# Two shared blocks moved between the experts' tiles, empty slots left out of the gather, and earlier loads

## The chip, the cores and the metric

The kernel runs on all eight cores of one Trainium2 chip. Every core runs the same program on its own two sequences of 2048 tokens (4096 tokens of width 1024); the cores exchange nothing. The time of a run is that of the slowest core, in microseconds (us).

## The reference

One layer of an attention block and a mixture-of-experts block, each with a layer norm before and behind it and a residual.

```
x = x + layernorm(attention(layernorm(x)))        # softmax(q k^T / 32), then weights^T-times-v
x = x + layernorm(ffn(layernorm(x)))
ffn(t) = sum over the token's experts e of c[t,e] * (silu(t W1[e]) * (t W3[e])) W2[e]     # routed
         + (silu(t Ws1) * (t Ws3)) Ws2                                                      # shared
```

There are 16 experts with an inner width of 512; a gate takes 4 of them for each token. The shared part has an inner width of 1024 and sees every token.

## The kernel before, in words

The program has four stages: the first norm and the value projection of the first sequence; the two attention sequences; the routing of the tokens to experts; and the feed-forward part with the closing norm. The change touches the first stage in one place and the feed-forward part in the rest.

**The units.** The feed-forward part is a list of units of 256 rows each, in the order of UNITS. Seven units of kind A apply the shared part to token blocks 0 to 6; ScalarE takes their results out of PSUM and SyncE stores them to accd in DRAM (store_z). They run while the routing is still being worked out. Then come 79 units of kind R, the routed tiles: 256 slots of one expert each (RT = 79, the largest number that 4096 tokens by 4 experts can need; whole tiles at the end, and a part of each expert's last tile, can be empty). Last come nine units of kind B, the shared part for blocks 7 to 15, whose results stay in PSUM.

**A routed tile.** POOL issues what it needs, in one order written out by hand: the gathers of W1, W3 and W2 from bf16 copies in DRAM (load_w, L536; for a tile with the same expert as the tile before, the index FAR is out of bounds and nothing is moved), the gather of two times 128 rows of 2112 bytes from xn2d, three tiles ahead (gather_x, L546), and the accumulating scatter of the two results into accd (add_rows, L567). There is one buffer for each weight and a ring of three for the rows. TensorE turns the rows (L726), multiplies by W1 and W3 (hidden, L824) and, one unit later, by W2 (down, L846). VectorE forms the slot weights (L1345) and the products (muls, L1357), and evicts one half of the result (L1367); ScalarE evicts the other (L1052).

Empty slots have a row of their own: lidx, the list by which gather_x reads, sends each to token row 0, and sidx, by which the scatter writes, sends each to a dump row behind the 4096 tokens.

**The tail.** 32 row tiles of 128 tokens are finished in the order COMB. For each, SyncE loads its sums from accd into a ring of eight (load_acc, L438) and its residual x1 into a ring of eight (load_x1, L433). For a block of kind B VectorE adds the PSUM result (L1378). Then come VectorE's statistics (L1103 to L1105), the root on ScalarE, the inverse on VectorE (L1110, L1111), the norm on ScalarE (L1065), the addition of x1 on POOL (L606; VectorE does the last two, L1487) and the store on SyncE (L458). The result is written over x1 in its buffer, so the load of residual c+8 waits until output c has landed. All of this goes through SyncE's one queue, in order: out(c), acc(c+8), x1(c+8), out(c+1), and so on.

**The start.** The x tiles of the first sequence go through four buffers (XS0). VectorE works through them in order: statistics of tile g+4, then the norm of tile g (L1124). POOL issues the load of Wq (L484) once nine tiles are normed.

Of the kernel before, what the change touches and what calls it, by code (L numbers as in the profile page):

```python
# [15 lines left out]
P = 128  # L16
# [15 lines left out]
FAR = 4096  # L32
DUMP = NTOK

# [8 lines left out]
UNITS = [("A", k) for k in range(NA)] + [("R", i) for i in range(RT)] + [("B", k) for k in range(NA, NBLK)]  # L43
NU = len(UNITS)
FIRST_B = NA + RT
HALVES = [1 if kind == "R" else 2 for kind, _ in UNITS]
H0 = [sum(HALVES[:n]) for n in range(NU)]

PAIRS = []
for _n in range(FIRST_B, NU + 1):  # L50
    if _n > FIRST_B:
        PAIRS.append((_n, UNITS[_n - 1][1], "B"))
    if _n - FIRST_B < NA:
        PAIRS.append((_n, _n - FIRST_B, "A"))
COMB = [2 * blk + q for _, blk, _ in PAIRS for q in range(2)]


def roots_at(p):

    turn, _, kind = PAIRS[p]  # L60
    return (turn, 2) if kind == "B" else (turn + 1, 1)


def norm_at(p):

    return roots_at(p + 1) if p + 1 < len(PAIRS) else (NU, 3)
# [31 lines left out]
def build():  # L98
# [26 lines left out]
    with contextlib.ExitStack() as ctx:  # L125
# [17 lines left out]
        lnb = sb("lnb", 10 * 12, F32)  # L143
        lnm = sb("lnm", 10 * 4, F32)
# [24 lines left out]
        d_x0, d_x1 = ring("d_x0", 4), ring("d_x1", 2)  # L169
# [3 lines left out]
        d_y, d_x1l, d_acc, d_out = ring("d_y", 4), ring("d_x1l", 8), ring("d_acc", 8), ring("d_out", 8)  # L173
# [8 lines left out]
        v_lmax, v_sm, v_ek, v_mm, v_p1, v_pos, v_I, v_idx = [sem("v_" + n) for n in ("lmax", "sm", "ek", "mm", "p1", "pos", "I", "idx")]  # L182
        v_sidx, v_cw, v_mul, v_y, v_z, v_stc, v_mc, v_o = [sem("v_" + n) for n in ("sidx", "cw", "mul", "y", "z", "stc", "mc", "o")]
# [12 lines left out]
        XS0 = RA[:, 12288:16384]  # L196
# [56 lines left out]
        I2 = [RGb[:, i * 8 * NI:(i + 1) * 8 * NI] for i in range(4)]  # L253
# [8 lines left out]
        lidx = XNBf[:, 704:704 + NI].bitcast(I32)  # L262
# [13 lines left out]
        x1l = [RG[:, i * 1024:(i + 1) * 1024] for i in range(8)]  # L276
# [34 lines left out]
        def xs(gti):  # L311
            if gti < TT:
                return XS0[:, (gti % 4) * D:(gti % 4 + 1) * D]
            return XS[:, (gti % 2) * D:(gti % 2 + 1) * D]

        def xs_landed(eng, gti):
            if gti < TT:
                eng.wait_ge(d_x0[gti % 4], 16 * (gti // 4 + 1))
            else:
                eng.wait_ge(d_x1[gti % 2], 16 * ((gti - TT) // 2 + 1))  # L320

        def y_evicted(eng, n, q, dh):

            kind, i = UNITS[n]
            if kind == "A":
                eng.wait_ge(s_y, 4 * n + 2 * q + dh + 1)
            elif kind == "R" and dh == 0:
                eng.wait_ge(s_y, 4 * NA + 2 * i + q + 1)
            elif kind == "R":
                eng.wait_ge(v_y, 2 * i + q + 1)  # L330
            else:
                eng.wait_ge(v_z, 4 * (n - FIRST_B) + 2 * q + dh + 1)
# [6 lines left out]

        def y_free(eng, n, q):  # L340

            kind, i = UNITS[n]
            if n >= 2 and UNITS[n - 2][0] == "A":
                eng.wait_ge(d_y[(2 * n + q) % 4], 16 * (n // 2))
            elif n >= 2:
                eng.wait_ge(d_add[q], 16 * (i - 1))
# [7 lines left out]
        def _(q):  # L354
            for gti in range(TT):
# [4 lines left out]
                if gti >= 4:  # L360
                    q.wait_ge(v_n1, gti - 3)
                q.dma_start(out=xs(gti), in_=rows(x_in, gti)).then_inc(d_x0[gti % 4], 16)
# [52 lines left out]
            def store_z(n):  # L415
                for h in range(2):
                    m = 2 * n + h
                    q.wait_ge(s_y, 4 * n + 2 * h + 2)
                    q.dma_start(out=rows(accd, 2 * UNITS[n][1] + h), in_=Y[m % 4]).then_inc(d_y[m % 4], 16)
# [10 lines left out]
            def load_x1(c):  # L430
                if c >= 8:
                    q.wait_ge(d_out[c % 8], 16 * (c // 8))
                q.dma_start(out=x1l[c % 8], in_=rows(x1d, COMB[c])).then_inc(d_x1l[c % 8], 16)  # L433

            def load_acc(c):
                if c >= 8:
                    q.wait_ge(g_o, c - 7)
                q.dma_start(out=acc[c % 8], in_=rows(accd, COMB[c])).then_inc(d_acc[c % 8], 16)  # L438

            q.wait_ge(v_sidx, 1)  # L440
            for c in range(8):
                load_x1(c)
# [6 lines left out]
            for pair, (n, blk, kind) in enumerate(PAIRS):  # L449
# [3 lines left out]
                for c in (2 * pair, 2 * pair + 1):  # L453
# [8 lines left out]
            for i in range(8):  # L462
                q.wait_ge(d_out[i], 16 * NT // 8)

        @block.gpsimd
        def _(g):
# [16 lines left out]
            g.wait_ge(v_n1, 9)  # L483
# [56 lines left out]
            def gather_x(n):  # L540
                i = UNITS[n][1]
                g.wait_ge(t_x, 2 * (n - 3) + 2)
                if i >= 3:
                    g.wait_ge(v_cw, 2 * (i - 2))
# [9 lines left out]
            def add_rows(i, h):  # L554

                n = NA + i
                if i == 0 and h == 0:
                    g.wait_ge(v_sidx, 1)
# [6 lines left out]
                g.wait_ge(v_y, 2 * i + h + 1)  # L565
                g.wait_ge(s_y, 4 * NA + 2 * i + h + 1)
                g.indirect_dma_start(out=accd, out_offset=bass.IndirectOffsetOnAxis(ap=col(sidx, 2 * i + h), axis=0),  # L567
                                     in_=Y[(2 * n + h) % 4], in_offset=None, bounds_check=last_a, oob_is_err=True,
# [3 lines left out]
            g.wait_ge(v_idx, 1)  # L572
# [11 lines left out]
            for i in range(RT):  # L584
                n = NA + i
                if i + 1 < RT:
                    g.wait_ge(t_h1, 2 * (H0[n] + 1))
                    load_w(W1, wb1, i + 1, d_w1)
                if i + 3 < RT:
                    gather_x(n + 3)  # L590
                if i >= 1:
                    g.wait_ge(t_y, 4 * n)
                    load_w(W2, wb2, i, d_w2)
                    add_rows(i - 1, 0)
                if i + 1 < RT:
                    g.wait_ge(t_h3, 2 * (H0[n] + 1))
                    load_w(W3, wb3, i + 1, d_w3)
                if i >= 1:
# [4 lines left out]
            def add_x1(c):  # L603
                g.wait_ge(s_nrm, c + 1)
                g.wait_ge(d_x1l[c % 8], 16 * (c // 8 + 1))
                g.tensor_tensor(out=x1l[c % 8], in0=acc[c % 8], in1=x1l[c % 8], op=ALU.add).then_inc(g_o, 1)  # L606
# [306 lines left out]
        def _(s):  # L913
# [89 lines left out]
            for gti in range(4):  # L1003
                sd(gti % 2, (v_st1, gti + 1), s_sd1)
            for gti in range(TT):
                take_xnT(gti)
                if gti + 4 < TT:
                    sd(gti % 2, (v_st1, gti + 5), s_sd1)
# [32 lines left out]
            def take_y(n):  # L1041
                kind, i = UNITS[n]
                for q in range(2):
                    m = 2 * n + q
                    for dh in range(2 if kind == "A" else 1):
                        s.wait_ge(t_y, 4 * n + 2 * q + dh + 1)
                        y_free(s, n, q)
                        if kind == "A":
                            s.copy(Y[m % 4][:, dh * 512:(dh + 1) * 512], bank(y_bank(n, q, dh))).then_inc(s_y, 1)
                        else:  # L1050
                            s.wait_ge(v_cw, 2 * i + q + 1)
                            s.activation(Y[m % 4][:, 0:512], bank(y_bank(n, q, 0)), AF.Identity, bias=0.0,  # L1052
                                         scale=col(wslot, 2 * i + q)).then_inc(s_y, 1)

            def combined(n, half):

                for p in range(len(PAIRS)):
                    c = 2 * p
                    if roots_at(p) == (n, half):
                        sd(6 + c % 4, (v_stc, c + 2), s_sdc, 2)  # L1060
                for p in range(len(PAIRS)):
                    if norm_at(p) == (n, half):
                        for c in (2 * p, 2 * p + 1):
                            s.wait_ge(v_mc, c + 1)
                            s.activation(acc[c % 8], acc[c % 8], AF.Identity, bias=mrstd(6 + c % 4),  # L1065
                                         scale=rstd(6 + c % 4)).then_inc(s_nrm, 1)
# [32 lines left out]
        def _(v):  # L1099
# [223 lines left out]
            def lists():  # L1323
# [4 lines left out]
                own.after(v.scalar_tensor_tensor(out=tokf, in0=hi, scalar=float(P), in1=lof, op0=ALU.mult, op1=ALU.add))  # L1328
                v.tensor_scalar(out=lidx, in0=tokf, scalar1=float(-P), scalar2=0.0, op0=ALU.add, op1=ALU.max).then_inc(v_idx, 1)
# [30 lines left out]
            def take_y(n):  # L1360
                i = UNITS[n][1]
                for q in range(2):
                    m = 2 * n + q
                    v.wait_ge(t_y, 4 * n + 2 * q + 2)
                    y_free(v, n, q)
# [153 lines left out]
```

## Time and profile before

| what | value |
|---|---|
| median of 3 runs | 2377.55 us (2359.74 to 2539.78) |
| the profiled execution | 2374.46 us |
| its span, first to last instruction, on the slowest core (core 0) | 2372.9 us |
| spans of the eight cores | 2321.3 to 2372.9 us |
| PE busy | 2139.2 us, 90% |
| routed tiles on core 0, end of the first to end of the last | 1124.8 to 2145.2 us |

A profile is one execution. The span leaves out the 1.6 us around the first and last instruction. Busy shares are means over stages that differ much, so the stages are read apart: the stretch of the start, that of the routed tiles, and the tail from about 2145 us on. A granted clock of 1.00 means 2.4 GHz for TensorE, and a mean below it that part of the stretch ran at 1.2 GHz. All rows are of core 0.

### The profile page before, as it was taken

How to read it: one execution, taken by the hardware profiler on the slowest of the kernel's cores; microseconds unless marked ns; L12 is line 12 of the kernel's file. 1: busy time of each engine (PE TensorE's matmuls, PEld its weight loads, DVE VectorE, ACT ScalarE, POOL GpSimd, SP SyncE). 2: the span in 40 equal slices, each digit the busy share in tenths (PEclk: the TensorE clock that was granted, in tenths of full speed). 3: DMA queues.
4: the chain of work that ended last, by engine and by line, in shares of the span. 5: the costliest groups of instructions: out<-in, count | busy, mean ns of one | idle time of the engine just before them, and what ended most of it. 6: DMA issues, size and time to landing. Idle time of an engine off the chain costs nothing.

```text
span 2372.9 us, 42104 instructions; the slowest of 8 cores (2321.3 to 2372.9 us)
## 1 busy us (share of the span) xinstructions
PE 2139.2 (90%) x14866; PEld 1393.8 (59%) x14866; DVE 900.1 (38%) x2100; ACT 830.0 (35%) x1150; POOL 791.9 (33%) x691
## 2 busy tenths in 40 slices
PE   5899988999998997998888989898899999898986
PEld 2444444554444555665666766666676766666764
DVE  6512467743245455662222222222222222223544
ACT  1233334422223443222333333333333333333653
POOL 0000001100001110002666656666566666651442
PEclk9899999999999998999999999999999999999998
DMA  7685569874545779605999988888888898986886
GB/s 165 135 189 67 76 149 213 209 126 86 98 80 131 213 178 126 131 36 203 175 208 197 168 175 180 168 181 185 176 161 182 145 162 177 113 128 144 254 263 212
DMA packets 119644, 377.76 MB, mean 159 GB/s; under 512 B 42896, under 2 KB 43024, under 8 KB 110608
## 3 DMA queue, kind: packets, MB, share of 16 engines
q0 software_dynamic: 73120, 238.93, 57.9%
q1 hardware_dynamic: 46320, 136.15, 17.5%
q8 instruction: 124, 2.03, 0.4%
q14 instruction: 80, 0.66, 0.1%
HBM read 493.15 MB, written 193.20 MB: 289 GB/s over the span
## 4 chain that ended last, share of the span: by engine, by line
PE 51%; DMA 27%; issue 7%; DVE 7%; POOL 4%; ACT 1%; SPq 1%; another core or an unknown queue 0%; DVEq 0%; POOLq 0%; ACTq 0%
PE PS L824 15%; DMA RA<-wb,XNB 10%; PE PS L846 10%; PE PS L672 9%; DMA accd<-RA,XNB 5%; PE PS L655 5%; DMA out<-RG 4%; PE PS L689 4%; PE PS L638 3%; DMA x1d<-RG 2%; DMA RG<-x 2%; POOL RA L536 2%; DMA RA<-x 2%; PE PS L726 2%; PE PS L709 2%
## 5 line engine op out<-in xcount | busy, mean ns | idle before, releaser
L824 PE MATMUL PS<-XS,RA 128*128 128x256 bf16 x5056 | 594.4, 277 | 53.6 <-DMA RA<-wb,XNB 47.2
L824 PEld LDWEIGHTS PS<-XS,RA 128*128 128x128 bf16 x5056 | 495.5, 99 | 120.1 <-issue 57.9
L846 PE MATMUL PS<-RA 128*128 128x512 bf16 x1264 | 299.2, 392 | 49.9 <-DMA RA<-wb,XNB 49.3
L1367 DVE TENSOR_SCALAR RA<-PS,RV 128x512 f32<-128x512 f32 x158 | 118.6, 751 | 551.3 <-PE PS L846 348.4
L975 ACT COPY XS<-PS 128x1024 bf16<-128x1024 bf16 x190 | 192.2, 1011 | 386.6 <-PE PS L726 366.2
L536 POOL DMA_INDIRECT RA<-wb,XNB x237 | 242.1, 1021 | 253.3 <-PE PS L824 113.5
L567 POOL DMA_INDIRECT accd<-RA,XNB x158 | 254.3, 1610 | 112.2 <-issue 60.0
L1357 DVE TENSOR_TENSOR RA<-RA,PS 128x512 bf16<-128x512 f32 x222 | 150.4, 687 | 354.8 <-PE PS L824 326.4
L846 PEld LDWEIGHTS PS<-RA 128*128 128x128 bf16 x1264 | 125.0, 100 | 198.6 <-issue 74.7
L824 PE MATMUL PS<-XS,RX 128*128 128x256 bf16 x2048 | 237.0, 277 | 1.3 <-DVE RA L1357 1.3
L1039 ACT ACTIVATE RA<-PS 128x512 f32<-128x512 f32 x222 | 130.8, 597 | 279.5 <-PE PS L824 276.3
L689 PE MATMUL PS<-RV,RA 128*128 128x512 bf16 x1024 | 226.3, 379 | 0.0
L672 PE MATMUL PS<-RX,RG 128*128 128x512 bf16 x1024 | 221.3, 379 | 2.1 <-ACT RG L942 2.1
L824 PEld LDWEIGHTS PS<-XS,RX 128*128 128x128 bf16 x2048 | 202.3, 99 | 28.8 <-issue 2.0
L546 POOL DMA_INDIRECT RT<-xn2d,XNB x158 | 159.4, 1009 | 134.3 <-issue 127.6
L496 POOL DMA_DIRECT2D wb<-w x48 | 23.8, 496 | 516.6 <-PE PS L672 213.8
L672 PEld LDWEIGHTS PS<-RX,RG 128*128 128x128 bf16 x1024 | 100.1, 98 | 123.4 <-issue 3.2
L689 PEld LDWEIGHTS PS<-RV,RA 128*128 128x128 bf16 x1024 | 98.1, 98 | 120.3 <-issue 6.1
L1052 ACT ACTIVATE RA<-PS,RV 128x512 f32<-128x512 f32 x158 | 108.6, 687 | 168.8 <-PE PS L846 99.1
L1148 DVE TENSOR_REDUCE smx<-PS 128x1 f32<-128x2048 f32 x32 | 73.3, 2292 | 222.2 <-PE PS L672 222.2
L526 POOL CAST RG<-RG 128x1024 bf16<-128x1024 f32 x32 | 33.4, 1042 | 329.8 <-ACT RG L996 329.8
L638 PE MATMUL PS<-RT,RX 128*128 128x512 bf16 x512 | 119.2, 392 | 18.4 <-ACT RX L927 17.8
(178 smaller groups left out, 2028.0 us busy)
## 6 DMA issues: line engine op xcount, KB each, us to landing
wb<-w POOLq DMA_DIRECT2D x48, 1024.0 KB, 11.9
RG<-x SPq DMA_DIRECT2D x32, 512.0 KB, 7.3
x1d<-RG SPq DMA_DIRECT2D x32, 512.0 KB, 7.2
RG<-x1d SPq DMA_DIRECT2D x32, 512.0 KB, 5.1
RV<-accd SPq DMA_DIRECT2D x32, 512.0 KB, 7.0
out<-RG SPq DMA_DIRECT2D x32, 512.0 KB, 5.5
accd<-XNB SPq DMA_DIRECT2D x20, 512.0 KB, 7.6
RA<-x SPq DMA_DIRECT2D x16, 512.0 KB, 5.3
```

The costliest lines, as they stand in the source:

```text
L536: g.indirect_dma_start(out=dst, out_offset=None, in_=src, in_offset=bass.IndirectOffsetOnAxis(ap=col(widx, i), axis=0), bounds_check=last_ ...
L546: g.indirect_dma_start(out=Xw[n % 3][:, h * ROW:(h + 1) * ROW], out_offset=None, in_=xn2d, in_offset=bass.IndirectOffsetOnAxis(ap=col(lidx ...
L567: g.indirect_dma_start(out=accd, out_offset=bass.IndirectOffsetOnAxis(ap=col(sidx, 2 * i + h), axis=0), in_=Y[(2 * n + h) % 4], in_offset= ...
L638: ins = t.matmul(bank(2 * (gti % 2) + eh), xnT[:, dt * S + tile * P:dt * S + (tile + 1) * P], WvT[:, eh * 4096 + dt * 512:eh * 4096 + (dt ...
L655: ins = t.matmul(bank(4 + k % 2), M[:, dt * D + j * P:dt * D + (j + 1) * P], xnT[:, dt * S + cc * CH:dt * S + (cc + 1) * CH], start=(dt == ...
L672: ins = t.matmul(bank(4 * (qb % 2) + kc), GT[:, dt * S + qb * P:dt * S + (qb + 1) * P], xnT[:, dt * S + kc * CH:dt * S + (kc + 1) * CH], s ...
L689: ins = t.matmul(bank(2 * (kb % 2) + dh), Ab[:, qc * S + kb * P:qc * S + (kb + 1) * P], V[:, qc * D + dh * 512:qc * D + (dh + 1) * 512], s ...
L824: ins = t.matmul(bank((0 if first else 2) + j)[:, (gp % 2) * 256:(gp % 2 + 1) * 256], W[:, c0:c0 + P], XT[n % 2][:, a * 256:(a + 1) * 256] ...
L846: ins = t.matmul(bank(y_bank(n, q, dh)), ab[n % 2][:, a * 256 + q * P:a * 256 + (q + 1) * P], W[:, a * D + dh * 512:a * D + (dh + 1) * 512 ...
L975: s.copy(blocks(XT[n % 2], DS)[:, :, q * P:(q + 1) * P], blocks(bankb(7), DS)).then_inc(s_xT, 1)
L1039: s.activation(silu[hh % 2][:, j * 512:(j + 1) * 512], bank(j), AF.Silu).then_inc(s_silu, 1)
L1357: v.tensor_tensor(out=ab[n % 2][:, hf * 1024 + j * 512:hf * 1024 + (j + 1) * 512], in0=silu[hh % 2][:, j * 512:(j + 1) * 512], in1=bank(2 ...
```

## The change

- UNITS gets a new kind, C: two shared units, blocks 7 and 8, behind routed tiles 26 and 52. Seven units of kind B are left. The result of a C unit stays on chip (ZC, in columns of RA and RG) and is added to the row's sums in the tail by VectorE, 128x1024 at a time.
- gather_x reads by sidx. A dump row lies beyond the bound of xn2d, so nothing is moved for an empty slot. lidx is gone, and the first gathers wait for sidx, which VectorE finishes a little later (L1335) than it did lidx (L1329).
- The ring of x1 residuals has six buffers instead of eight (two gave way to ZC). Five of the loads are issued among the A units, the sixth where all eight were issued before. So 26 loads are left that wait for an output, where there were 24.
- The start has eight x buffers; ScalarE computes roots only two tiles ahead, and Wq is loaded after ten normed tiles.
- In the tail the first turn takes stored blocks 0 and 1, the second B with blocks 2 and 3, and each later turn one B and one stored block (4, 5, 6, then 7 and 8 of kind C). VectorE takes the early ones ahead of the products of the turn's shared unit.

```diff
+NC = 2
+C_AFTER = {RT // 3 * (k + 1): NA + k for k in range(NC)}
+UNITS = [("A", k) for k in range(NA)]
+for _i in range(RT):
+    UNITS.append(("R", _i))
+    if _i in C_AFTER:
+        UNITS.append(("C", C_AFTER[_i]))
+FIRST_B = len(UNITS)
+UNITS += [("B", k) for k in range(NA + NC, NBLK)]
...
-        d_x0, d_x1 = ring("d_x0", 4), ring("d_x1", 2)
+        d_x0, d_x1 = ring("d_x0", 8), ring("d_x1", 2)
...
-        XS0 = RA[:, 12288:16384]
+        XS0 = [RA[:, c:c + D] for c in (*range(0, 4096, D), *range(12288, 16384, D))]
...
-        x1l = [RG[:, i * 1024:(i + 1) * 1024] for i in range(8)]
+        x1l = [RG[:, i * 1024:(i + 1) * 1024] for i in range(NX1)]
+        ZC = {NA: RA[:, 14336:16384], NA + 1: RG[:, 6144:8192]}
...
-                if gti >= 4:
-                    q.wait_ge(v_n1, gti - 3)
+                if gti >= 8:
+                    q.wait_ge(v_n1, gti - 7)
...
+            def load_x1(c):
+                if c >= NX1:
+                    q.wait_ge(d_out[c % NX1], 16 * (c // NX1))
+                q.dma_start(out=x1l[c % NX1], in_=rows(x1d, COMB[c])).then_inc(d_x1l[c % NX1], 16)
...
                 if n == 2:
                     store_scores(1)
+                    q.wait_ge(t_gm, NT)
+                    q.wait_ge(t_gt, NT)
+                    for k in range(2):
+                        q.wait_ge(d_x1s[k], 16 * (NT // 2))
+                    for c in range(NX1 - 1):
+                        load_x1(c)
...
             q.wait_ge(v_sidx, 1)
-            for c in range(8):
-                load_x1(c)
+            load_x1(NX1 - 1)
+            for n in range(NA, FIRST_B):
+                if UNITS[n][0] == "C":
+                    load_rows(n)
...
-                    q.dma_start(out=rows(out_t, COMB[c]), in_=x1l[c % 8]).then_inc(d_out[c % 8], 16)
+                    q.dma_start(out=rows(out_t, COMB[c]), in_=x1l[c % NX1]).then_inc(d_out[c % NX1], 16)
                     if c + 8 < NT:
                         load_acc(c + 8)
-                        load_x1(c + 8)
+                    if c + NX1 < NT:
+                        load_x1(c + NX1)
...
-            g.wait_ge(v_n1, 9)
+            g.wait_ge(v_n1, 10)
             g.dma_start(out=Wq_b, in_=Wq).then_inc(d_wq, 16)
...
-                                         in_offset=bass.IndirectOffsetOnAxis(ap=col(lidx, 2 * i + h), axis=0),
+                                         in_offset=bass.IndirectOffsetOnAxis(ap=col(sidx, 2 * i + h), axis=0),
...
-            g.wait_ge(v_idx, 1)
+            g.wait_ge(v_sidx, 1)
...
+                    if UNITS[n][0] == "C":
+                        v.tensor_copy(y_buf(n, q)[:, 512:1024], bank(y_bank(n, q, 1))).then_inc(v_y, 1)
+                        continue
...
+                    elif kind == "C":
+                        n = UNITS.index((kind, blk))
+                        v.wait_ge(s_y, SY[n, q, 0])
+                        v.wait_ge(v_y, VY[n, q, 1])
+                        v.tensor_tensor(out=a, in0=a, in1=ZC[blk][:, q * D:(q + 1) * D], op=ALU.add).then_inc(v_zc, 1)
...
             for n in range(FIRST_B, NU + 1):
...
+                for p in early:
+                    combine_first(p)
                 if n < NU:
                     muls(n, 0)
+                inverses(n, True)
+                for p in early:
+                    combine_rest(p)
```

TensorE's order around the first C unit, in the changed kernel (L765 turns rows, L863 with RX is the shared unit's hidden layer and with RA a routed tile's, L885 is the second layer):

```order
L863 MATMUL PS<-XS,RA 128x256 x32
L885 MATMUL PS<-RA 128x512 x16
L765 MATMUL PS<-identb,RT 128x128 x8
L863 MATMUL PS<-XS,RA 128x256 x32
L765 MATMUL PS<-identb,RT 128x128 x8
L863 MATMUL PS<-XS,RX 128x256 x32
L885 MATMUL PS<-RA 128x512 x16
L765 MATMUL PS<-identb,RT 128x128 x8
L863 MATMUL PS<-XS,RX 128x256 x96
L765 MATMUL PS<-identb,RT 128x128 x8
L863 MATMUL PS<-XS,RA 128x256 x32
L885 MATMUL PS<-RM,RA 128x512 x32
```

The C unit's hidden layer (32 and 96 matmuls) now stands between the hidden layers of routed tiles 26 and 27. Tile 26's second layer follows the first 32 of them, and the C unit's second layer (32 matmuls, RM) stands between the two halves of tile 27's hidden layer.

SyncE's queue near the end of the tail, before (L458 is out, L438 the sums, L433 the residual):

```order
L458 DMA out<-RG 128x1024 [waits g_o]
L438 DMA RV<-accd 128x1024 [waits g_o]
L433 DMA RG<-x1d 128x1024 [waits d_out6]
L458 DMA out<-RG 128x1024 [waits g_o]
L438 DMA RV<-accd 128x1024 [waits g_o]
L433 DMA RG<-x1d 128x1024 [waits d_out7]
L458 DMA out<-RG 128x1024 [waits g_o] x6
L458 DMA out<-RG 128x1024 [waits v_o] x2
```

and in the changed kernel (L496, L460, L454):

```order
L496 DMA out<-RG 128x1024 [waits g_o]
L460 DMA RV<-accd 128x1024 [waits g_o]
L454 DMA RG<-x1d 128x1024 [waits d_out5]
L496 DMA out<-RG 128x1024 [waits g_o]
L454 DMA RG<-x1d 128x1024 [waits d_out0]
L496 DMA out<-RG 128x1024 [waits g_o]
L454 DMA RG<-x1d 128x1024 [waits d_out1]
L496 DMA out<-RG 128x1024 [waits g_o] x4
L496 DMA out<-RG 128x1024 [waits v_o] x2
```

The residual load still stands right behind the output whose landing it waits for; two more such pairs are there, and six outputs are left behind the last of them instead of eight.

VectorE at the first turn of the tail, before:

```order
L1367 TENSOR_SCALAR RA<-PS,RV 128x512 [waits t_y,d_add1,v_cw]
L1357 TENSOR_TENSOR RA<-RA,PS 128x512 [waits t_h3,s_silu,t_y] x4
L1103 BN_STATS lnb<-RV 128x6 [waits d_acc0]
L1104 BN_STATS lnb<-RV 128x6
L1105 BN_AGGR lnm<-lnb 128x2 [waits v_own]
```

and in the changed kernel:

```order
L1406 TENSOR_SCALAR RA<-PS,RV 128x512 [waits t_y,d_add1,v_cw]
L1394 TENSOR_TENSOR RA<-RA,PS 128x512 [waits d_acc0,d_acc1,t_h3,s_silu,t_y]
L1394 TENSOR_TENSOR RA<-RA,PS 128x512 [waits t_h3,s_silu,t_y]
L1141 BN_STATS lnb<-RV 128x6
L1142 BN_STATS lnb<-RV 128x6
```

The wait for the first two sums moved ahead of the products (L1394) of the first shared unit.

## Rows read from the trace of the kernel before

**Rows 1.** The page: its first line, and TensorE's line of part 1.

```profile
span 2372.9 us, 42104 instructions; the slowest of 8 cores (2321.3 to 2372.9 us)
...
PE 2139.2 (90%) x14866; PEld 1393.8 (59%) x14866; DVE 900.1 (38%) x2100; ACT 830.0 (35%) x1150; POOL 791.9 (33%) x691
```

**Rows 2.** Timeline of the start: start us, length, engine, line, operation [idle before, releaser].

```profile
54.41 0.56 POOL L484 DMA_DIRECT2D RA<-Wq  x1 [48.50 <-DVE RG L1124]
...
76.38 0.69 DVE L1103 BATCH_NORM_STATS2 lnb<-RA 128x6 f32<-128x512 f32 x1 [10.71 <-DMA RA<-x]
```

**Rows 3.** Timeline where the routed tiles begin.

```profile
1084.46 0.25 DVE L1329 TENSOR_SCALAR XNB<-RV 128x158 int32<-128x158 f32 x1
...
1085.22 0.32 DVE L1335 SCALAR_TENSOR_TENSOR XNB<-RV 128x158 int32<-128x158 f32 x1
...
1096.65 4.21 SPq L433 DMA_DIRECT2D RG<-x1d  x8
...
1116.13 1.22 PE L824 MATMUL PS<-XS,RA 128*128 128x256 bf16 x5 [3.93 <-DMA RA<-wb,XNB]
```

**Rows 4.** Windows: stretch, length, busy by engine, PE clock, DMA share, GB/s.

```profile
1428.30:1451.00 22.70, 22.70 (x197) 17.49 (x195) 6.04 (x16) 9.19 (x12) 15.70 (x14) 1.00 0.75 127
1280.10:1306.80 26.70, 23.17 (x197) 17.42 (x195) 6.13 (x16) 9.19 (x12) 17.55 (x15) 1.00 0.99 243
1451.00:1478.80 27.80, 23.14 (x196) 17.39 (x194) 6.14 (x16) 9.19 (x12) 16.98 (x15) 1.00 0.99 229
1794.20:1823.40 29.20, 24.83 (x196) 18.29 (x194) 6.14 (x17) 9.19 (x12) 17.57 (x15) 0.94 0.92 222
...
1857.40:1870.60 13.20, 11.46 (x99) 8.61 (x97) 3.06 (x8) 4.60 (x6) 9.20 (x8) 1.00 0.91 154
1933.50:1949.10 15.60, 13.15 (x100) 9.06 (x97) 3.04 (x8) 4.59 (x6) 9.07 (x8) 0.89 1.00 138
2024.30:2109.40 85.10, 72.35 (x580) 52.72 (x578) 18.36 (x49) 27.56 (x36) 48.70 (x41) 0.96 0.99 119
2109.40:2145.20 35.80, 34.47 (x291) 26.17 (x289) 9.05 (x21) 13.78 (x18) 15.74 (x12) 1.00 0.60 101
```

**Rows 5.** Windows over the 15 pairs of tiles with a new expert: the sum's row.

```profile
sum 451.40, PE 370.17 PEld 270.30 DVE 91.63 ACT 137.85 POOL 262.70; mean PE 24.68 PEld 18.02 DVE 6.11 ACT 9.19 POOL 17.51
```

**Rows 6.** The chain of waits from 2145 to 2300 us, its shares by line.

```profile
by line: DMA out<-RG 62.8%; DMA accd<-RA,XNB 11.2%; issue 4.5%; DMA RV<-accd 4.3%; SPq L433 3.5%; PE PS L846 2.3%; PE PS L824 2.3%; SPq L412 2.1%; POOL RG L606 1.5%; DVE lnb L1103 1.3%; DVE lnb L1104 1.2%; POOL accd L567 1.0%; ACT RV L1065 
```

**Rows 7.** Waits of SyncE's queue, 2190 to 2345 us: total, times, longest.

```profile
SPq L432 <- DMA out<-RG: 111.0, 24, 6.0
SPq L455 <- POOL RG L606: 19.3, 1, 19.3
```

**Rows 8.** Timeline of SyncE's queue in the tail.

```profile
2162.90 5.14 SPq L438 DMA_DIRECT2D RV<-accd  x8
...
2190.10 0.34 SPq L458 DMA_DIRECT2D out<-RG  x1
...
2337.18 0.38 SPq L458 DMA_DIRECT2D out<-RG  x1
```

**Rows 9.** Timeline of VectorE at the end of the tail.

```profile
2363.67 4.50 DVE L1487 TENSOR_TENSOR RG<-RV,RG 128x1024 f32<-128x1024 f32 x2 [2.60 <-ACT RV L1065]
```

**Rows 10.** The page, part 6: DMA issues, KB each, median us to landing.

```profile
RG<-x1d SPq DMA_DIRECT2D x32, 512.0 KB, 5.1
...
out<-RG SPq DMA_DIRECT2D x32, 512.0 KB, 5.5
```

**Rows 11.** The chain of waits, 2300 to 2373 us: the last shared unit on TensorE.

```profile
2315.60 0.45 PE PS L726 x8
2316.04 13.97 PE PS L824 x128
2330.02 6.91 PE PS L846 x32
```

**Rows 12.** Windows: a stretch of the tail.

```profile
2210.00:2260.00 50.00, 50.00 (x398) 37.35 (x397) 28.08 (x67) 33.70 (x39) 22.78 (x10) 1.00 0.79 245
```

More of the change, by code:

```diff
@@ L32 @@
 FAR = 4096
+NX1 = 6
 DUMP = NTOK
@@ L252, in build @@
         o_ += 2 * NI
-        I2 = [RGb[:, i * 8 * NI:(i + 1) * 8 * NI] for i in range(4)]
+        I2 = [RGb[:, 16384 - (i + 1) * 8 * NI:16384 - i * 8 * NI] for i in range(4)]
         assert o_ <= 16384
@@ L338, in xg_landed, with y_buf @@
             eng.wait_ge((d_xg if routed else d_xs)[n % 3], 32 * len(turns))
+        def y_buf(n, q):
+            kind, i = UNITS[n]
+            if kind == "C":
+                return ZC[i][:, q * D:(q + 1) * D]
+            return Y[(2 * (n if kind == "A" else i) + q) % 4]
         def y_free(eng, n, q):
             kind, i = UNITS[n]
-            if n >= 2 and UNITS[n - 2][0] == "A":
+            if kind == "A" and n >= 2:
                 eng.wait_ge(d_y[(2 * n + q) % 4], 16 * (n // 2))
-            elif n >= 2:
+            elif kind == "R" and i < 2:
+                eng.wait_ge(d_y[(2 * i + q) % 4], 16 * len(range(i, NA, 2)))
+            elif kind == "R":
                 eng.wait_ge(d_add[q], 16 * (i - 1))
@@ L448, in _ @@
                 load_acc(c)
-            for pair, (n, blk, kind) in enumerate(PAIRS):
+            for pair, (n, _, _, _) in enumerate(PAIRS):
                 while loaded < min(n + 5, NU):
@@ L583, in _ @@
             gather_x(NA + 2)
-            for i in range(RT):
-                n = NA + i
-                if i + 1 < RT:
+            for n in range(NA, FIRST_B):
+                kind, i = UNITS[n]
+                routed = kind == "R"
+                if routed and i + 1 < RT:
                     g.wait_ge(t_h1, 2 * (H0[n] + 1))
                     load_w(W1, wb1, i + 1, d_w1)
-                if i + 3 < RT:
+                if UNITS[n + 3][0] == "R":
                     gather_x(n + 3)
-                if i >= 1:
-                    g.wait_ge(t_y, 4 * n)
+                if routed and i >= 1:
+                    g.wait_ge(t_y, 4 * (RU[i - 1] + 1))
                     load_w(W2, wb2, i, d_w2)
                     add_rows(i - 1, 0)
-                if i + 1 < RT:
+                if routed and i + 1 < RT:
                     g.wait_ge(t_h3, 2 * (H0[n] + 1))
                     load_w(W3, wb3, i + 1, d_w3)
-                if i >= 1:
+                if routed and i >= 1:
                     add_rows(i - 1, 1)
@@ L1002, in _ @@
             s.wait_ge(g_const, 1)
-            for gti in range(4):
+            for gti in range(2):
                 sd(gti % 2, (v_st1, gti + 1), s_sd1)
@@ new lines, in combine_rest @@
+            def combine_rest(p):
+                turn, blk, kind, _ = PAIRS[p]
+                for q in range(2):
+                    c = 2 * p + q
+                    if kind == "B":
+                        v.wait_ge(v_z, 4 * (turn - 1 - FIRST_B) + 2 * q + 2)
+                    elif kind == "C":
+                        v.wait_ge(v_zc, 2 * (blk - NA) + q + 1)
+                    if c >= 8:
+                        v.wait_ge(s_nrm, c - 7)
+                    stats(6 + c % 8, acc[c % 8], v_stc)
```

183 lines of the change are left out of this document (88 added, 95 removed).

## The prediction

> **What bounds the kernel now.** I read the page first: TensorE is busy 90% of a span of 2372.9 us on the slowest core [rows 1], so a gain is either less TensorE work or fewer of its waits, and the change removes no matrix work. Then come the three stretches that it touches, each in the view that shows its limit.
>
> At the start VectorE norms one x tile after another and sits idle once, 10.71 us, for a load of x; POOL had issued the load of Wq 22 us before that wait ended [rows 2].
>
> Among the routed tiles the windows show two regimes. A pair of tiles without a new expert takes 22.70 us, all of it busy TensorE, with the DMA engines at 0.75. A pair in which the expert changes takes 26.7 us or more at a share of 0.92 to 0.99 (the fastest and two others are shown) [rows 4]; there are 15 of them, 451.4 us in sum [rows 5]. A third case is odd: near the end six tiles take 85.1 us at a share of 0.99, although only 119 GB/s move; the three tiles behind them take 35.8 us at 0.60 [rows 4]. Whole empty tiles stand last, and gathers run three tiles ahead: I take the six for the stretch in which only empty slots are gathered, all from token row 0, and the three for the one in which nothing is gathered any more. So an empty slot keeps an engine much longer than its bytes would: 119 GB/s fill the engines here, and 243 GB/s move in the fastest boundary pair.
>
> In the tail the chain of waits names the landing of outputs for 62.8% of the time [rows 6]. SyncE waited for such a landing 24 times, 111.0 us, and for POOL's sum only once, at the beginning [rows 7]. Its queue goes output, sums, residual, and the residual waits for the output just issued: 23 steps from 2190.10 to 2337.18 us [rows 8], 6.40 us each. TensorE has no gap from 2210 to 2260 us either [rows 12]; which of the two paces the tail is the largest question here.
>
> **The sum**, against the profiled execution, 2374.46 us (the median of the runs shown is 3.1 us above it). Core 0 stays the slowest, since every core gets the same edits.
>
> *Start.* With eight buffers all sixteen x tiles are asked for before Wq, so the wait goes: **-10.7**. Wq is asked for one tile later; the gap it causes would show on TensorE, hence 0 to -10.7, and I take the whole, since the wait in the row is for x alone.
>
> *Where routed tiles begin.* Eight residual loads stand together, and TensorE then waits 3.93 us for weights [rows 3]. Seven of them are moved or dropped: -3.9. The first gathers wait for L1335 rather than L1329, 85.54 against 84.71 at their ends: +0.8. Together **-3.1** (0 if the weights were late anyway). The five early loads lie on SyncE among the A units and wait only for earlier work; 2.5 MB there cost nothing that TensorE waits for, as its weights are resident, and at worst the 3.9 us return.
>
> *Empty slots.* 79 tiles of 256 slots hold 16,384 entries, so 3,840 are empty, 8.1 MB at 2112 bytes. Six all-empty tiles at the steady 11.35 us (half of 22.70) take 68.1 rather than 85.1 us: **-17.0** (between 0 and that, the three without a gather take 11.9 each). Two single tiles, 13.20 and 15.60 us at 0.91 and 1.00, are of the same kind: 28.8 to 22.7, **-6.1**. Of the 15 boundary pairs, 451.4 us, the best case is that all come to the fastest, 26.7: -50.9; the worst is 0, as the weights remain. I take half, **-25.5**: an expert's last tile is half empty on the average, and the fastest pair is probably one with hardly any empty slot.
>
> *Two C units.* The last shared unit takes 13.97 + 6.91 + 2 x 0.45 = 21.8 us of TensorE [rows 11], so two put **+43.6** among the routed tiles. Each stands at a boundary that on core 0 has a new expert: these pairs take 27.8 and 29.2 us [rows 4], 11.6 above two steady ones. All three weights of the new tile can land during the unit's 21.8 us, but part of the 11.6 is counted above: half, **-5.8** (0 to -11.6). Their row loads and four evictions lie beside engines that are a third busy [rows 1], 0.
>
> *Tail.* Before, from the first load of sums (2162.90) to the end of the span: 210.0 us. After: 27.2 to the first output, as before; then 26 steps of 6.40, the last up to the residual load of row 31, 166.4; its landing, 5.1; VectorE's sum, 4.50 / 2; the last output, 5.5 [rows 8 to 10]. That is 206.5: **-3.5**. Two shared units fewer save nothing more, because SyncE's steps, not TensorE, set the pace. The step has the same 1.5 MB, so 6.40 stays; with SyncE's longest wait, 6.0, and 0.9 of issuing it is 6.9, or +13 over 26. The new wait of VectorE for two sums ahead of the products holds the first shared unit's second layer until about 2170 and, behind it, TensorE; the single 19.3 us wait for POOL [rows 7] covers that, and seven units need 7 x 21.8 = 152.6 us in a tail of 206. If that cover went, it would cost about 15.
>
> Sum: -10.7 - 3.1 - 17.0 - 6.1 - 25.5 + 43.6 - 5.8 - 3.5 = -28.1, so **2346**.
>
> For the step of 6.40 the Trainium skill ("DMA: Bandwidth & Descriptors", section on the anatomy of one DMA) has a rule: about 2.0 us fixed, and bytes over 436 GB/s. It is written for POOL's path. By it half a megabyte lands in 3.2 us, a step would be about 4.1, 26 of them 107 us, and TensorE would set the tail, which is the first rival below. The trace's median of 5.5 us for outputs [rows 10] speaks against it.
>
> **Rivals.**
>
> *The tail is TensorE's.* It is busy 50.00 of 50 us there [rows 12]. If it paces the tail, two units fewer shorten it by their whole 43.6 and the C units cost nothing in all: 2374.5 - 68.2 = **2306**. Against it: SyncE waited for the landing of outputs at every step and never again for POOL [rows 7], which it would if results came late. Chance 0.12.
>
> *Empty slots cost only their bytes.* 8.1 MB at the 243 GB/s of the fastest pair are 33 us of the engines over 79 tiles, 0.42 each. Only in the 30 + 2 + 6 saturated tiles does this lengthen anything, 16 us instead of the 48.6 above: **2379**. For it: weights alone may fill the boundaries. Against it: 119 GB/s at 0.99. Chance 0.14. By the rate in the same section of the Trainium skill ("DMA: Bandwidth & Descriptors", anatomy of one DMA), 436 GB/s, the 8.1 MB would be 18.6 us in all; the fastest window here moves 243.
>
> *The routed stage gives nothing back* (the other side). The C units are paid in full; boundary pairs are long because there is one buffer for each weight and POOL asks for the next only when TensorE is done with it; an empty slot skipped still costs its share. Then 17.0, 6.1, 25.5 and 5.8 stay: 2346.4 + 54.4 = **2401**, slower than before. The place is the wait of TensorE for weights at each new expert, and it is slower as soon as the stage gives back less than 43.6 - 10.7 - 3.1 - 3.5 = 26.3 us. For it: the pair of 29.2 us has a lower share, 0.92, than the fastest, 0.99. Against it: the six empty tiles, which have no new weights to wait for. Chance 0.10. The change not doing what it says would be this case too: if skipped slots were still read.
>
> **How the numbers follow.** The forecast has 0.56, the rivals 0.12, 0.14 and 0.10, and 0.08 is for what no row shows, on either side. The forecast's own range is 2315 (all of 50.9 and 11.6) to 2376 (half of the 25.5 and a slower step). I give 2305 to 2388: it takes in the first rival and the second with a few us for its bounds, and leaves out the third. About 2% is what a measurement of this kernel can tell from no change: below 2327 lie the first rival, the low end of the forecast (0.14) and half of the unknown, 0.30; above 2422 only the far ends, 0.05; between them 0.65.
>
> **What would show it.** Right: no VectorE wait for x near 76 us; boundary pairs at 28 us or less; the last routed tiles at 11.4 each, with far less DMA time at the same bytes; two stretches of 21.8 us of RX matmuls with no wait for weights behind them; 26 SyncE waits for outputs at about 6.4, and some 206 us from the first sums to the end. Wrong: a tail near 170 us with waits for POOL (first rival), empty tiles still at 14 us (second or third), or a shared unit in the tail that waits for VectorE long after 2170's counterpart.

## The result, and the profile after

The changed kernel takes 0.9892 of the time before, with a 95% interval of 0.9854 to 0.9931, about 26 us less. The forecast was 2346 against a profiled 2374.5, a ratio of 0.988. In some executions of either kernel the cores of one die run at a lower granted clock and end later; the ratio leaves these out, which is why it differs from that of the plain medians (2413.0 after and 2376.72 us before, of 26 runs each), and for two of the experiments the stages are given on the cores of the other die alone. The profiled execution after took 2333.82 us, 40.6 us less than the one before, so the stages below add up to more than the 26 us. Its page begins, as in [rows 1]:

```profile
span 2332.2 us, 41933 instructions; the slowest of 8 cores (2290.5 to 2332.2 us)
...
PE 2116.5 (91%) x14694; PEld 1393.1 (60%) x14866; DVE 903.5 (39%) x2099; ACT 826.8 (35%) x1150; POOL 793.2 (34%) x691
```

TensorE has the same work in a shorter span, 91% of it busy, so waits have gone (the weight loads, 14866 as before, count the work; 172 matmul records are missing from this trace). The slowest core is now core 2; before it was core 0. A core's span also moves from run to run (core 0's from 2301.0 to 2341.8 us in the executions after that the ratio uses), so the table gives core 0, on which the prediction rests, and the mean of the eight cores. The stages are cut at the first softmax reduction, the first and the last routed tile (at the start of VectorE's last eviction), the first load of sums, and the end.

| stage, change in us | predicted | core 0 | mean of 8 |
|---|---|---|---|
| start, up to the first softmax reduction | -10.7 | -12.5 | -11.4 |
| from there to the first routed tile | -3.1 | -15.3 | -8.1 |
| last nine routed tiles | -17.0 | -18.5 | -13.0 |
| pairs with a new expert, without a C unit | -25.5 | -30.1 | -18.9 |
| two C units with the tiles around them | +37.8 | +34.6 | +37.5 |
| other tiles | -6.1 | +0.4 | -4.2 |
| last routed tile to the first load of sums | 0 | -4.8 | -2.3 |
| tail, from the first load of sums | -3.5 | -8.9 | -9.8 |
| sum | -28.1 | -55 | -30.2 |

The windows of core 0 after, with the columns of [rows 4]: the two pairs with a C unit inside, the six tiles that gather nothing, and the three behind them; then, from the same view over the 13 pairs with a new expert and no C unit, the sum's row.

```profile
1418.06:1463.32 45.26, 44.60 (x372) 33.92 (x370) 10.27 (x23) 14.77 (x20) 18.87 (x17) 1.00 0.64 153
1765.70:1812.00 46.30, 44.60 (x372) 33.91 (x370) 10.27 (x22) 14.77 (x20) 18.78 (x17) 1.00 0.67 151
2001.39:2069.58 68.19, 68.18 (x580) 52.33 (x578) 18.22 (x49) 27.20 (x36) 48.42 (x41) 1.00 0.67 101
2069.58:2103.82 34.24, 34.17 (x292) 26.17 (x290) 9.01 (x21) 13.78 (x18) 15.73 (x12) 1.00 0.72 127
```

```profile
sum 364.34, PE 310.20 PEld 230.81 DVE 79.35 ACT 119.39 POOL 223.50; mean PE 23.86 PEld 17.75 DVE 6.10 ACT 9.18 POOL 17.19
```

The six tiles fell from 85.1 us at a share of 0.99 [rows 4] to 68.19 at 0.67, TensorE busy throughout. The two single tiles of 13.20 and 15.60 us [rows 4] came to 11.33 each; core 0's 37 other tiles got longer by as much, 0.18 us each on the mean. A pair with a C unit takes 45.3 and 46.3 us, of which 44.5 are the work of two tiles and one unit (22.70 + 21.8): the new expert's weights cost nearly nothing there. The two units so cost 34.6 us on core 0, and 34.4 to 41.1 on the others. The 13 other pairs took 394.4 us before (451.40 less 27.8 and 29.2 [rows 4, 5]).

In the tail the chain of waits (2110 to 2260 us, core 0) and the waits of SyncE's queue look as in [rows 6, 7]:

```profile
by line: DMA out<-RG 64.8%; PE PS L863 8.7%; DMA accd<-RA,XNB 5.2%; PE PS L885 4.6%; issue 3.6%; DMA RV<-accd 3.5%; SPq L454 3.4%; POOL RG L645 1.6%; SPq L442 1.5%; DVE lnb L1141 0.9%; DVE lnb L1142 0.8%; ACT RV L1103 0.8%; PE PS L765 0.6%;
```

```profile
SPq L453 <- DMA out<-RG: 122.6, 26, 6.2
SPq L493 <- POOL RG L645: 20.1, 2, 16.5
```

There are 26 waits for outputs, as said, at a step of 6.28 us (mean of the cores; 6.37 before). The first output comes 22.8 us after the first load of sums, and the end 12.5 us after the last residual load. Before, with 24 steps, it came 30.5 us after it, and the chain there ran over the last shared units on TensorE [rows 11].

### The profile page after: what moved, and what is told of

Same layout as the page of the kernel before. It is cut to its first block, busy times and chain, and to the rows that moved or that the text cites. A ratio compares the mean times of both kernels' runs of the same rounds, so it can differ in the third digit from the quotient of the medians.

```text
span 2332.2 us, 41933 instructions; the slowest of 8 cores (2290.5 to 2332.2 us)
## 1 busy us (share of the span) xinstructions
PE 2116.5 (91%) x14694; PEld 1393.1 (60%) x14866; DVE 903.5 (39%) x2099; ACT 826.8 (35%) x1150; POOL 793.2 (34%) x691
## 4 chain that ended last, share of the span: by engine, by line
PE 57%; DMA 26%; issue 6%; DVE 6%; POOL 3%; ACT 1%; SPq 1%; DVEq 0%; POOLq 0%; another core or an unknown queue 0%; ACTq 0%
PE PS L863 19%; PE PS L711 9%; PE PS L885 9%; DMA RA<-wb,XNB 9%; DMA out<-RG 6%; PE PS L694 5%; PE PS L677 4%; PE PS L728 4%; DMA accd<-RA,XNB 4%; DMA RG<-x 2%; PE PS L765 2%; DMA RT<-xn2d 2%; DMA x1d<-RG 2%; PE PS L748 1%; POOL RA L575 1%
## 5 line engine op out<-in xcount | busy, mean ns | idle before, releaser
L863 PE MATMUL PS<-XS,RA 128*128 128x256 bf16 x5056 | 596.3, 277 | 61.1 <-DMA RA<-wb,XNB 52.7
L863 PEld LDWEIGHTS PS<-XS,RA 128*128 128x128 bf16 x5056 | 494.6, 99 | 131.4 <-issue 68.5
L1394 DVE TENSOR_TENSOR RA<-RA,PS 128x512 bf16<-128x512 f32 x222 | 148.6, 686 | 399.5 <-PE PS L863 375.2
L885 PE MATMUL PS<-RA 128*128 128x512 bf16 x1185 | 268.6, 379 | 17.6 <-DMA RA<-wb,XNB 13.9
L863 PE MATMUL PS<-XS,RX 128*128 128x256 bf16 x2048 | 239.0, 278 | 15.6 <-DVE RA L1394 15.6
L863 PEld LDWEIGHTS PS<-XS,RX 128*128 128x128 bf16 x2048 | 203.2, 100 | 41.2 <-issue 13.7
L728 PE MATMUL PS<-RV,RA 128*128 128x512 bf16 x995 | 221.3, 380 | 4.4 <-issue 4.2
L885 PEld LDWEIGHTS PS<-RA 128*128 128x128 bf16 x1264 | 123.1, 98 | 146.3 <-issue 14.1
L885 PE MATMUL PS<-RM,RA 128*128 128x512 bf16 x496 | 116.1, 392 | 22.8 <-DVE RV L1420 18.8
```

The source lines that it names most:

```text
L728: ins = t.matmul(bank(2 * (kb % 2) + dh), Ab[:, qc * S + kb * P:qc * S + (kb + 1) * P], V[:, qc * D + dh * 512:qc * D + (dh + 1) * 512], s ...
L863: ins = t.matmul(bank((0 if first else 2) + j)[:, (gp % 2) * 256:(gp % 2 + 1) * 256], W[:, c0:c0 + P], XT[n % 2][:, a * 256:(a + 1) * 256] ...
L885: ins = t.matmul(bank(y_bank(n, q, dh)), ab[n % 2][:, a * 256 + q * P:a * 256 + (q + 1) * P], W[:, a * D + dh * 512:a * D + (dh + 1) * 512 ...
L1394: v.tensor_tensor(out=ab[n % 2][:, hf * 1024 + j * 512:hf * 1024 + (j + 1) * 512], in0=silu[hh % 2][:, j * 512:(j + 1) * 512], in1=bank(2 ...
```

## Experiments

Stage times are means over the eight cores, of one profiled execution each, unless cores are named. The routed stage runs from the first to the last routed tile, the drain from there to the first load of sums, the tail from there to the end. Every diff is against the changed kernel.

### The empty slots: row 0, or 256 different rows

```diff
-                                         in_offset=bass.IndirectOffsetOnAxis(ap=col(sidx, 2 * i + h), axis=0),
+                                         in_offset=bass.IndirectOffsetOnAxis(ap=col(lidx, 2 * i + h), axis=0),
```

In the first run lidx is as before: an empty slot reads row 0.

> The changed kernel, but an empty slot gathers token row 0 again. Theory of the prediction (an empty slot that gathers row 0 holds a DMA engine far longer than its bytes would): the nine last routed tiles go back from 104.7 to about 118 us (mean of the eight cores), boundary pairs without a C unit from 28.1 to about 29.5, the routed stage as a whole gets 30 to 45 us longer. Rival (an empty slot costs only its bytes): at most 16 us. Rival (nothing given back by skipping): 0, within 5.

In the second an empty slot reads row p of 128 or 128 + p, so the bytes are the same and no two slots of a tile share a row.

> The changed kernel, but an empty slot gathers a row, and each of the 256 slots of a tile a different one (rows 0 to 255); as many bytes as with row 0. If it is the one shared row that is slow: the last nine tiles stay near 105 us (up to 109), the boundary pairs near 28, the routed stage within 10 us of the changed kernel. If it is the bytes: the last nine near 118 and the stage as in the run with row 0.

Windows of core 0 over the six empty tiles, and the sum over the 13 pairs: with row 0,

```profile
1992.81:2075.24 82.43, 70.18 (x569) 52.34 (x574) 18.39 (x48) 27.55 (x36) 48.10 (x41) 0.96 1.00 120
```

```profile
sum 368.59, PE 306.08 PEld 230.07 DVE 79.80 ACT 119.44 POOL 221.08; mean PE 23.54 PEld 17.70 DVE 6.14 ACT 9.19 POOL 17.01
```

and with different rows:

```profile
1998.95:2066.95 68.00, 67.68 (x574) 52.30 (x578) 18.38 (x49) 27.55 (x36) 48.43 (x41) 1.00 0.84 146
```

```profile
sum 364.12, PE 308.20 PEld 231.75 DVE 79.77 ACT 119.40 POOL 220.41; mean PE 23.71 PEld 17.83 DVE 6.14 ACT 9.18 POOL 16.95
```

With row 0 the routed stage is 1048.9 us against 1013.6 in the changed kernel: +35 (+27 on cores 0 to 5; on cores 6 and 7 the steady tiles took 12.0 and 12.6 us in this run, 11.3 and 11.5 in the changed kernel), the nine last tiles 117.2 against 104.7. With different rows it is 1010.9 and 104.6, the same as when nothing is gathered. So the bytes cost nothing: 146 GB/s move at a share of 0.84 where 120 GB/s filled the engines. What cost was that many slots read the same row. The rival that priced empty slots by bytes falls, and so does the one in which skipping gives nothing back.

What goes and comes back with the shared row is mostly TensorE's wait for the gather of W2, ahead of the second layer. Core 0, 1095 to 2145 us: before, in the changed kernel, with row 0, with different rows.

```profile
PE PS L846 <- DMA RA<-wb,XNB: 49.3, 22, 4.4
```

```profile
PE PS L885 <- DMA RA<-wb,XNB: 16.4, 12, 2.1
```

```profile
PE PS L886 <- DMA RA<-wb,XNB: 39.5, 17, 5.5
```

```profile
PE PS L886 <- DMA RA<-wb,XNB: 16.9, 12, 2.3
```

On core 0 the boundary pairs hardly moved, 368.6 with row 0 against 364.3. Most of core 0's 30 us there came from elsewhere; over eight cores a pair took 29.49 before, 29.00 with row 0 and 28.06 in the changed kernel. What the other 0.5 us per pair is, no run settled. The clock is not all of it: 66 of the 106 pairs ran at a mean clock below 1.00 before, 60 with row 0 and 56 in the changed kernel, but the pairs at 1.00 differ too, with means of 27.55, 27.18 and 26.66 us.

### No C units

```diff
-NC = 2
+NC = 0
```

> The changed kernel without C units (nine shared units in the tail again, all other edits kept). Theory of the prediction (SyncE's chain of output landings sets the tail): the routed stage loses 36 to 38 us, the tail from the first load of sums stays at 195 to 207 us (26 steps of 6.3), the whole gets about 30 us faster than the changed kernel, 2300. Rival (TensorE sets the tail): the tail gets two units longer, 235 to 240, and the whole 5 us slower than the changed kernel, 2340. Between the two if nine units (196 us and a start of some 20) just outlast the chain: a tail of about 215.

On cores 0 to 3 the routed stage took 962.8 us and the tail 222.3. The routed stage fell by more than expected (1013.6 is the mean of the eight in the changed kernel, and the same cores had 1021.9). The tail lies between the theories: core 0's queue still waits for outputs 26 times, but also for POOL, and TensorE is busy nearly to the end.

```profile
SPq L453 <- DMA out<-RG: 120.1, 26, 6.2
SPq L493 <- POOL RG L645: 36.4, 4, 15.1
```

```profile
2200.00:2250.00 50.00, 49.90 (x391) 37.26 (x392) 20.61 (x40) 17.97 (x22) 13.20 (x6) 1.00 0.74 229
```

The end comes 31 to 33 us after the last residual load. So nine shared units outlast the chain, and seven don't: the two C units take 24.5 us off the tail and put 38 (last table below) to 59 on the routed stage. In the changed kernel they therefore cost more than they save. The shortest execution without them took 2306.49 us, near the 2300 expected; the changed kernel's shortest was 2332.8.

### Residual loads two steps later

```diff
-                    if c + NX1 < NT:
-                        load_x1(c + NX1)
+                    if c >= LAG and c - LAG + NX1 < NT:
+                        load_x1(c - LAG + NX1)
```

with LAG = 2: the load of residual c+4 stands behind output c, and waits for output c-2.

> The changed kernel, but SyncE loads the residual of row tile c+6 two steps later, behind output c+2, so that it waits for a landing that is mostly over. Theory (the wait for the landing of the output just issued paces the tail): the 26 waits shrink from 4.5 us each to below 1.5, the step from 6.3 to 4.6 to 5.5, the tail from 198 to 170 to 185 us, the whole 12 to 28 us faster. Rival (TensorE or the bytes set the pace): tail within 4 us of 198.

Waits of SyncE's queue and windows of the tail, core 0:

```profile
SPq L494 <- POOL RG L646: 104.8, 29, 16.9
SPq L454 <- DMA out<-RG: 21.2, 10, 3.4
```

```profile
2150.00:2200.00 50.00, 46.49 (x357) 34.25 (x358) 27.89 (x70) 32.14 (x37) 24.20 (x11) 0.97 0.93 297
2200.00:2250.00 50.00, 48.59 (x370) 35.11 (x371) 30.84 (x62) 30.80 (x35) 21.40 (x9) 1.00 0.97 323
```

The step fell from 6.28 to 5.31 us and the tail from 197.8 to 183.1. The wait for the output just issued was the pace of the changed kernel's tail; without it the DMA engines are nearly full, an output takes 7.2 us to land on core 0 (median; 5.8 in the changed kernel), and SyncE waits for POOL's sums instead. The cores end 14.4 us earlier on the mean, but the slowest did not gain: the execution took 2334.55 us, because on cores 5 and 7 the routed stage, which the edit does not touch, was 26 to 28 us longer than in the changed kernel's profile.

### Products first at the first turn

```diff
+                if n == FIRST_B:
+                    muls(n, 0)
+                    muls(n, 1)
                 for p in early:
                     combine_first(p)
-                if n < NU:
+                if FIRST_B < n < NU:
                     muls(n, 0)
...
-                if n < NU:
+                if FIRST_B < n < NU:
                     muls(n, 1)
```

> The changed kernel, but at the first turn of the tail VectorE does all four products of the shared unit before it waits for the first sums, as before. Theory (that wait of TensorE, about 11 us, is covered by SyncE's chain): the wait goes, and the tail stays at 198 within 3 us (mean of the eight cores). Rival (it is on the path): 8 to 11 us less.

TensorE's longest wait in the changed kernel's tail, on core 0, is

```profile
PE PS L863 <- DVE RA L1394: 12.6, 1, 12.6
```

and it is gone with the edit, but others for VectorE grew from 18.1 us in 5 waits:

```profile
PE PS L885 <- DVE RV L1420: 29.6, 7, 8.7
```

The tail went from 197.8 to 194.5, nearly all of it before the first output (22.8 to 19.6); the step stayed at 6.27. The cover held but for 3.3 us.

### Four x buffers

```diff
-        XS0 = [RA[:, c:c + D] for c in (*range(0, 4096, D), *range(12288, 16384, D))]
+        XS0 = [RA[:, c:c + D] for c in range(12288, 16384, D)]
...
-                if gti >= 8:
-                    q.wait_ge(v_n1, gti - 7)
+                if gti >= 4:
+                    q.wait_ge(v_n1, gti - 3)
```

> The changed kernel with four x buffers at the start again. Theory (the load of Wq ahead of the last x tiles in the DMA queues is what VectorE waited for): an idle time of about 10 us on VectorE near 76 us comes back, and attention begins 9 to 12 us later (mean first softmax reduction at 198 to 201 instead of 188.7 us). Rival (the start is bound by Wq and Wk, or by TensorE): within 3 us of 188.7.

Timeline of VectorE, core 0:

```profile
80.47 0.69 DVE L1141 BATCH_NORM_STATS2 lnb<-RA 128x6 f32<-128x512 f32 x1 [12.30 <-DMA RA<-x]
88.72 0.69 DVE L1141 BATCH_NORM_STATS2 lnb<-RA 128x6 f32<-128x512 f32 x1 [4.22 <-DMA RA<-x]
```

Attention begins at 206.4 instead of 188.7 us: +17.7, more than expected, and later than before the change (200.0). The wait for x behind Wq is back: on core 0 Wq is issued at 56.91, and the x load issued at 56.4 lands in 3.6 us, the two issued at 60.4 and 64.3 in 19.6 and 24.3. In the changed kernel all x loads are issued by 51.0, and Wq at 59.33. A second wait follows, for the last x tile; Wk is issued at 68.71, while that tile is on its way (before, at 80.96, when all x had landed). That Wk is the cause of the second wait is not shown. The eight buffers are worth the start's gain; without them the other two edits of the start (roots two tiles ahead, Wq a tile later) leave it 6 us later than before.

### All residual loads where the routed tiles begin

```diff
-                    for c in range(NX1 - 1):
-                        load_x1(c)
...
-            load_x1(NX1 - 1)
+            for c in range(NX1):
+                load_x1(c)
```

> The changed kernel, but all six first residual loads are issued together where the routed tiles begin, none among the A units. Theory (loads ahead of the first weights in the DMA queues delay the first routed tile): the wait for weights of about 4 us at its start comes back, from attention to the first routed tile 3 to 4 us more than 903.5 (mean of the eight cores). Rival (the weights are late for another reason): 0.

Timeline, core 0, with the edit, and then in the changed kernel:

```profile
1061.82 3.03 SPq L454 DMA_DIRECT2D RG<-x1d  x6
...
1083.14 5.07 PE L858 MATMUL PS<-XS,RA 128*128 128x256 bf16 x32 [4.35 <-DMA RA<-wb,XNB]
```

```profile
1073.52 0.57 SPq L454 DMA_DIRECT2D RG<-x1d  x1
...
1078.74 1.01 PE L765 MATMUL PS<-identb,RT 128*128 128x128 bf16 x8 [1.77 <-DMA RT<-xn2d,XNB]
```

The wait for weights is back, 4.35 us, and the stretch from the first softmax reduction to the first routed tile took 908.0 instead of 903.5. In nine other runs, none of which moves these loads, it took 903.1 to 905.8, so the moved loads were worth 2 to 5 us. Before it took 911.6; the other 3 to 6 us of the table's -8.1 are not explained by a part of the change.

### Combinations

Without C units, with residual loads two steps late and products first:

> No C units, residual loads two steps late, products first at the first turn. If nine shared units on TensorE are what the tail costs without C (196 us, no wait at the first turn): tail 203 to 212 instead of 222, routed stage 970, whole 2285 to 2300 on an undisturbed chip. If the bytes of the tail limit it as with C (step 5.3): the same or less. If the wait at the first turn is covered: tail stays at 222.

Routed stage 970.4, tail 205.9: as expected for nine units on TensorE. The whole, 2315.13 us, was expected at 2285 to 2300. The late loads and the early products together took 16 us off the tail of the version without C units. With the same two edits, and the two C units behind tiles 77 and 78:

```diff
-C_AFTER = {RT // 3 * (k + 1): NA + k for k in range(NC)}
+C_AFTER = {RT - NC + k: NA + k for k in range(NC)}
```

> The two C units right behind routed tiles 77 and 78 instead of 26 and 52, residual loads two steps late, products first. Their matmuls then lie in the time in which the last scatters and the first sums are on their way (12 us and 23 us, mean of the eight cores). Theory (TensorE's work is the bound of the tail once SyncE's chain is loosened, and the drain is idle time for it): routed stage about 992 (one C unit inside), from the last routed tile to the end 180 to 190 instead of 209, whole 2280 to 2295. Rival (C units pay only where they hide weights): the two C units cost their 21.8 us each, no faster than with C at 26 and 52 and late residual loads, 2300 or more.

On cores 4 to 7 the routed stage took 978.8, the drain 9.4 and the tail 192.8, 1181 in all; the version without C units had 955.9, 12.9 and 205.3 on the same cores, 1174. From the last routed tile to the end that is 202 us, where 180 to 190 were expected: TensorE's work in the drain is not free. The first output comes 37 us after the first load of sums instead of 19, which gives back what the units filled.

With C units at 26 and 52, and without, on one chip:

> The changed kernel (C units behind tiles 26 and 52) with residual loads two steps late and products first. By the runs so far: routed stage 1012, drain 12.5, tail 178 to 183 (step 5.3, the bytes), 1203 to 1208 us from the first routed tile to the end, against 1223 in the changed kernel. If TensorE sets the tail, the 11 us of its wait come off as well: 172.

> The version without C units, residual loads two steps late and products first, again, on the same chip as the same version with C units. By the stage times so far: routed stage 970, drain 12.6, tail 206, 1189 in all, so 14 to 19 us faster than with C units, and 2.5 to 3.5% faster than the kernel before. Rival (C units pay once SyncE's chain is loose): not faster than with them.

| | routed stage | drain | tail | mean end of the cores |
|---|---|---|---|---|
| C at 26 and 52, late loads, products first | 1006.9 | 12.1 | 177.9 | 2287.9 |
| no C, late loads, products first | 968.5 | 13.0 | 206.2 | 2279.7 |

A window of the tail, core 0, with C and then without:

```profile
2200.00:2250.00 50.00, 48.58 (x391) 37.40 (x391) 33.38 (x70) 29.98 (x34) 21.65 (x9) 1.00 0.98 321
```

```profile
2200.00:2250.00 50.00, 49.84 (x408) 38.64 (x409) 20.09 (x44) 24.60 (x29) 14.03 (x6) 1.00 0.77 248
```

Without C units the nine units' 196 us (9 x 21.8) are nearly the whole tail of 206.2, so it is TensorE's. With them the seven units' 153 leave 25 us of 177.9, and the DMA engines are at 0.98 in this window; that they pace it is likely, not shown, as TensorE is at 48.58 of 50 too. C units cost 38.4 us in the routed stage and save 28.3 in the tail, so leaving them out gains 8 us at the mean end of the cores, half of what was expected; the rival by which they pay once the queue is loosened falls. The tail of 177.9 fits the bytes (178 to 183) and not a tail of TensorE's (172). The version without them takes 0.9774 (0.9661 to 0.9887) of the time of the kernel before, 2.3% less where 2.5 to 3.5 were expected. That is better than the changed kernel by its middle (0.9892), though the two intervals overlap; the ratio of the version with C units is too uncertain to rank it (0.9901 to 1.0326).

## Why the prediction came out, point by point

- **The time** came out as forecast, -1.1% against -1.2%, but partly by luck: in the mean of the cores the three terms for empty slots were too large by 12.5 us together, those for the start, the first routed tile, the drain and the tail too small by 14.3. Core 0, whose rows gave the sum, changed by -55, twice the forecast, and did not stay the slowest.
- **Start**, -10.7: -11.4. The mechanism is shown by the return of the wait with four buffers, and by the landing times of the x loads behind Wq.
- **Where routed tiles begin**, -3.1: 2 to 5 by the run with late loads, so right in mechanism and, within the scatter, in size. The rest of the measured -8.1, and the drain's -2.3, were not forecast, and no run explains them.
- **Empty slots**, -48.6 in three terms: 27 to 35 by the run with row 0. The term of the last tiles was right on core 0 (-17.0 against -18.5; -13.0 in the mean). The term that failed is the boundary pairs, -25.5, half of a range: -18.9 over the eight cores from before to after, and only 0.94 us per pair, some 13, when row 0 comes back (4.3 on core 0). The two single tiles, -6.1, came to the steady time as forecast, but other tiles of core 0 took as much more, and with row 0 only one of the two grew again, to 14.3. The reason given, that an empty slot holds an engine longer than its bytes would, is shown, and sharper than it was put: it is the shared row. The sign "at the same bytes" was wrong: skipped slots move nothing, and the six tiles moved about 3 MB less (101 GB/s over 68.19 us, 119 over 85.1).
- **C units**, +43.6 and -5.8: +37.5, near to +37.8, by some luck. On core 0, for which it was worked out, a new expert's weights are hidden almost fully behind a unit, so 9.0 of the 11.6 us came off and not half, +34.6; the mean also has cores such as core 2, whose units stand at no new expert (+40.3).
- **Tail**, -3.5: -9.8. The 26 steps at 6.28, and 12.5 us from the last residual load to the end (12.9 forecast), are as worked out; the first output was mis-sized, 27.2 taken from core 0, the longest of the cores, where 22.8 came. The sentence that two shared units fewer save nothing more failed: without C units the same program has a tail of 222.3, because nine units then outlast the chain. The other edits (two more steps, the new order) cost some 15 us of tail, 207.7 to 222.3, and the C units' 24.5 hide this. The first rival, a tail of TensorE, was wrong for the changed kernel; for its version without C units it holds for the last 31 to 33 us, and for the whole tail once the loads come late.
- **The DMA rule**: the shortest landing of an output in the changed kernel took 2.9 us, the median 5.7, with loads of sums and residuals of the same size in flight. By the Trainium skill ("DMA: Bandwidth & Descriptors", section on the anatomy of one DMA) it would be about 3.2 us, an estimate from a figure for POOL's path. The shortest landing is near that, the median is not.

## What to carry to other kernels

Padding entries of a gather should be skipped or pointed at different rows; here one shared row filled the DMA engines at 120 GB/s, where 243 moved in the fastest boundary pair [rows 4]. A wait for a transfer that stands in a queue right behind its issue can pace the queue by the landing time (6.28 us a step here, 5.31 without it); issue the dependent load some steps later. Moving work from one stage into another pays only as far as the stage that loses it is bound by that work; here the C units cost 38 us and saved 24.5, and with the queue loosened 28.3.

## What was not expected of the hardware

The same bytes at the same place cost 82.4 us for six tiles when all slots read one row and 68.0 when each reads its own (DMA share 1.00 at 120 GB/s against 0.84 at 146 GB/s), and not gathering them at all gains no more (68.2 at 0.67). In the tail the engines reached 323 GB/s at a share of 0.97 with the residual loads two steps late, against 245 GB/s at 0.79 [rows 12].
